# Attention with quadratic features on eight cores: GpSimd's key products in eight pieces, second rows by transfers, queries' transfers ahead of sums

### What does this kernel compute?

```python
def taylor_feature_map(x):                       # 16 features per head
    x2 = x[..., :, None] * x[..., None, :]
    off, diag = x2[..., IU, JU], jnp.square(x)   # pairs i < j
    return jnp.concatenate([ones, x / RRD, diag / (RD * R2), off / RD], axis=-1)
q, k, v = (heads of hidden_states @ W.T)         # 4 x 1024 x 128, 16 heads
q, k = taylor_feature_map(q), taylor_feature_map(k)
kv = jnp.cumsum(k[..., None, :] * v[..., :, None], axis=2)
y = jnp.einsum('bhtD,bhtdD->bhtd', q, kv)
denom = jnp.sum(q * jnp.cumsum(k, axis=2), axis=-1, keepdims=True) + EPS
return (y / denom) @ Wo.T
x = layernorm(x + attention(x)); x = layernorm(x + gated recurrence(x)); ...
```

### What does the change do?

GpSimd forms the products of the keys for one group in eight instructions of 272 elements in each partition in place of one of 2176 (except for group 0), and the two small instructions beside them, `factors` and `own_pairs`, come behind the products. The product that made `k_lo_second` on GpSimd (a mask of lower rows, `second`) goes; a memset once and four transfers for each unit take its place. SyncE issues the transfers of the queries' rows ahead of those of the sums. At the start the transfers that the first scores need come first, the first scores stand ahead of `sums_before(0)`, and VectorE's steps have a new order. VectorE's `divide`, `moments_step` and `normalise_step` move within the groups, and `one_over_deviation` with them.

```diff
+            def move_first_rows():
+                first, then = (lambda h: slice(STRIP * h, STRIP * h + HEAD_ROWS)), (lambda h: slice(STRIP * h + HEAD_ROWS, STRIP * (h + 1)))
+                q, k, moved = q_rows[0], k_rows[0], rows_moved
+                sp.wait_ge(low_done, rows_at("q", 0) + 1)
+                sp.wait_ge(high_done, high_to("q", 0) + 1)
+                for h in range(HPG):
+                    sp.dma_start(q[0][then(h), :].bitcast(F32), q_lo[first(h), :].bitcast(F32)).then_inc(moved, LOADED)
+                sp.wait_ge(low_done, rows_at("k", 0) + 1)
+                sp.wait_ge(high_done, high_to("k", 0) + 1)
+                for h in range(HPG):
+                    sp.dma_start(k[0][then(h), :].bitcast(F32), k[0][first(h), :].bitcast(F32)).then_inc(moved, LOADED)
+                sp.wait_ge(moved, FIRST_MOVES * LOADED)
+                for h in range(HPG):
+                    sp.dma_start(q[1][first(h), :].bitcast(F32), q_lo[then(h), :].bitcast(F32)).then_inc(moved, LOADED)
+                    sp.dma_start(k[1][first(h), :].bitcast(F32), k[1][then(h), :].bitcast(F32)).then_inc(moved, LOADED)
+
+            def move_second(n):
+                sp.wait_ge(low_done, rows_at("k", n) + 1)
+                if n >= 1:
+                    sp.wait_ge(scores_ready, scores_to(UNIT_GROUPS * n - 1, N_QUADS - 1))
+                else:
+                    sp.wait_ge(strips_ready, ZEROED)
+                for h in range(HPG):
+                    then = slice(STRIP * h + HEAD_ROWS, STRIP * (h + 1))
+                    sp.dma_start(k_lo_second[then, :].bitcast(F32), k_lo[n % 2][then, :].bitcast(F32)).then_inc(second_done, LOADED)
+
-            move_rows("q", 0)
-            move_rows("k", 0)
+            move_first_rows()
+            move_second(0)
...
             for g in range(N_GROUPS):
                 b, gi = divmod(g, GROUPS)
+                if g >= UNIT_GROUPS and g % UNIT_GROUPS == 0:
+                    move_second(g // UNIT_GROUPS)
+                for kind, n in next_rows(g):
+                    if kind == "q":
+                        move_rows(kind, n)
                 if g >= 1:
                     move_sums(keep, sp, g - 1, range(HPG), y_moved[(g - 1) % 2])
                 for kind, n in next_rows(g):
-                    move_rows(kind, n)
+                    if kind == "k":
+                        move_rows(kind, n)
...
             pe.wait_ge(c_in, CONSTANTS * LOADED)
-            sums_before(0)
             pe.wait_ge(const, 7)
             score(0, 0)
+            sums_before(0)
...
-            DIVIDED = (((), (2,), (5, 6), ()), ((), (3,), (7,), ()), ((), (4,), (), ()), ((0, 1), (), (), ()))
+            DIVIDED = (((), (1,), (5,), ()), ((), (2, 3), (6, 7), ()), ((), (4,), (), ()), ((0,), (), (), ()))
...
                 for b in next_batch(g, OUT_GROUP):
                     scan_inputs(b)
+                for b in normalised_batch(g):
+                    moments_step(b)
                 at(g, turn_in)
...
                 at(g, next_values)
+                for b in next_batch(g, OUT_GROUP):
+                    keys_again(b)
+                at(g, mask, 5)
+                for b in normalised_batch(g):
+                    normalise_step(b)
                 for n in DIVIDED[3][g % GROUPS]:
                     at(g, divide, n)
-                for b in next_batch(g, OUT_GROUP):
-                    keys_again(b)
-                for b in finished_batch(g):
-                    moments_step(b)
-                for b in normalised_batch(g):
-                    normalise_step(b)
-                at(g, mask, 5)
...
             low("q", 0)
             low("k", 0)
-            dve.wait_ge(values_out, 1)
-            dve.wait_ge(strips_ready, 3)
-            values_in(0)
-            keys_again(0)
             scan_inputs(0)
             dve.wait_ge(c_in, CONSTANTS * LOADED)
             nc.vector.tensor_copy(far_sums[:, :, :], far_sums_in[:, :, :]).then_inc(const, 1)
+            keys_again(0)
+            dve.wait_ge(values_out, 1)
+            dve.wait_ge(strips_ready, 3)
+            for g in range(GROUPS):
+                values_in(g)
             add_count(0)
-            for g in range(1, GROUPS):
-                values_in(g)
...
-            def second_rows(n):
-                ...
-                nc.gpsimd.tensor_scalar(k_lo_second[:, :], k_lo[n % 2][:, :].bitcast(F32), second[:, 0:1], None, ALU.mult).then_inc(second_done, 1)
+            nc.gpsimd.memset(k_lo_second[:, :].bitcast(F32), 0.0).then_inc(strips_ready, 1)
...
+            def pairs(g, first, shifts):
+                b, gi = divmod(g, GROUPS)
+                if g >= 1:
+                    pool.wait_ge(state_summed, 2 * g - 1)
+                terms = k_tok[b % 2][:, gi, :, 0:TERMS]
+                shifted = bass.AP(terms.tensor, terms.offset + 1 + first, [*terms.ap[:2], [1, shifts], terms.ap[2]])
+                here = slice(first * TERMS, (first + shifts) * TERMS)
+                nc.gpsimd.tensor_tensor(features[:, :, here].rearrange("p n (s f) -> p n s f", f=TERMS),
+                                        terms.rearrange("p n (a f) -> p n a f", a=1).to_broadcast([P, FAR_TILES * HPG, shifts, TERMS]), shifted, ALU.mult)
...
-            features_of(0)
-            pool.wait_ge(c_in, CONSTANTS * LOADED)
+            factors(0)
+            pairs(0, 0, SHIFTS)
+            own_pairs(0)
             for g in range(N_GROUPS):
                 b, gi = divmod(g, GROUPS)
-                if g % UNIT_GROUPS == 0:
-                    second_rows(g // UNIT_GROUPS)
+                if b >= 1 and gi == NORM_GROUP:
+                    one_over_deviation(nc, pool, rec, b - 1, slice(0, NT))
                 if g + 1 < N_GROUPS:
-                    features_of(g + 1)
-                if b >= 1 and gi == OUT_GROUP:
-                    one_over_deviation(nc, pool, rec, b - 1, slice(0, NT))
+                    for first in range(SHIFTS):
+                        pairs(g + 1, first, 1)
+                    factors(g + 1)
+                    own_pairs(g + 1)
```

More of the change, by code:

```diff
@@ L198, in attention @@
         far_bias = sb("far_bias", [P, 2])
-        second = sb("second", [P, 1])
         far_sums_in, far_sums = sb("far_sums_in", [P, 2, P]), sb("far_sums", [P, 2, P], F32R)
@@ L266, in attention @@
         ROW_MOVES = {"q": 2 * HPG, "k": 3 * HPG}
+        FIRST_MOVES, ZEROED = 2 * HPG, 4
         moves_to = lambda n: (n + 1) * sum(ROW_MOVES.values()) - HPG * (n >= 0)
@@ L273, in attention @@
         SCALE = 1.0 / (FEAT ** 0.5)
-        KEYS, CONSTANTS = 3, 7
+        KEYS, CONSTANTS = 3, 6
         rows_at = lambda kind, n: 2 * n + (n == 0) * (kind == "k") + (n > 0) * (kind == "q")
@@ L299, in turned_batch @@
             return (g // GROUPS - 2,) if g % GROUPS == TURN_GROUP and g >= 2 * GROUPS else ()
-        USERS = [("q", 0), ("k", 0), ("values", 0), ("tok", 0), ("before", 0), *(("quad", (0, 0, pair)) for pair in range(HPG // 2))]
+        USERS = [("q", 0), ("k", 0), ("values", 0), ("tok", 0), *(("quad", (0, 0, pair)) for pair in range(HPG // 2)), ("before", 0)]
         for g in range(N_GROUPS):
@@ L350, in _ @@
             sp.dma_start(far_bias[:, :], io["far_bias"]).then_inc(c_in, LOADED)
-            sp.dma_start(second[:, :], io["second"]).then_inc(c_in, LOADED)
             sp.dma_start(wv_strips[:, :, :], io["wv_strips"]).then_inc(c_in, LOADED)
@@ L362, in move_rows @@
                 rows, moved = (q_rows if kind == "q" else k_rows)[n % 2], rows_moved
-                before_this = moves_to(n - 1) + (ROW_MOVES["k" if n else "q"] if (kind == "q") == (n > 0) else 0)
-                if before_this:
-                    sp.wait_ge(moved, before_this * LOADED)
+                before_this = moves_to(n - 1) + (ROW_MOVES["k"] if kind == "q" else 0)
+                sp.wait_ge(moved, before_this * LOADED)
                 sp.wait_ge(low_done, rows_at(kind, n) + 1)
@@ L371, in move_rows @@
                         sp.dma_start(rows[1][first(h), :].bitcast(F32), q_lo[then(h), :].bitcast(F32)).then_inc(moved, LOADED)
[L372 to L376, removed]
                 else:
@@ L458, in score @@
                     pe.wait_ge(low_done, 2 * (unit + 1))
-                    pe.wait_ge(rows_moved, moves_to(unit) * LOADED)
+                    pe.wait_ge(rows_moved, (moves_to(unit) if g else FIRST_MOVES) * LOADED)
                     if g % UNIT_GROUPS:
-                        pe.wait_ge(second_done, unit + 1)
+                        pe.wait_ge(second_done, HPG * LOADED * (unit + 1))
                 to = 0
@@ L690, in low @@
                     if n >= 2:
-                        dve.wait_ge(second_done, n - 1)
+                        dve.wait_ge(second_done, HPG * LOADED * (n - 1))
                     to, scale, high = k_lo[n % 2], 1.0, k_rows[n % 2][0]
@@ L872, in _, with factors @@
             nc.gpsimd.tensor_scalar(padding, padding, keep["real"][:, 0:1], None, ALU.mult).then_inc(strips_ready, 1)
```

(32 more changed lines are left out.)

### What does the profiler show before the change?

How to read it: one execution, slowest core, us unless ns; L and a number is a source line. 1 busy time by engine, 2 the same in 40 slices (tenths; PEclk the granted TensorE clock), 3 DMA queues, 4 the chain that set the end, 5 groups by cost and what they waited for, 6 DMA issues and landing times. The chain is left out here.

```text
span 623.9 us, 12862 instructions; the slowest of 8 cores (611.3 to 623.9 us)
## 1 busy us (share of the span) xinstructions
PE 496.6 (80%) x4692; PEld 311.5 (50%) x4692; DVE 453.3 (73%) x910; ACT 415.6 (67%) x693; POOL 260.6 (42%) x251
## 2 busy tenths in 40 slices
PE   4378778878878887877887877899489999997765
PEld 2333435335345444344343444445368888885554
DVE  2545585477687579587478675875889999998575
ACT  2376669469559488558378666296369899886554
POOL 3521743343236245037144230020476776656424
PEclk9678989779889799889689999999779999998798
DMA  4651432132242133242033201800000000000000
GB/s 96 123 122 22 83 52 47 23 55 46 55 68 35 19 60 48 53 64 40 14 52 55 61 9 32 238 31 1 1 0 2 2 2 2 1 2 1 1 0 18
DMA packets 14160, 25.50 MB, mean 41 GB/s; under 512 B 5585, under 2 KB 8274, under 8 KB 13842
## 3 DMA queue, kind: packets, MB, share of 16 engines
q1 hardware_dynamic: 14066, 24.62, 20.7%
q10 hardware_dynamic: 32, 0.07, 0.1%
HBM read 9.99 MB, written 0.26 MB: 16 GB/s over the span
## 5 line engine op out<-in xcount | busy, mean ns | idle before, releaser
L627 ACT ACTIVATE att_probs<-att_slot,att_one 128x1024 f32<-128x1024 f32 x160 | 168.5, 1112 | 104.8 <-PE att_slot L467 103.5
L792 DVE SCALAR_TENSOR_TENSOR att_probs<-att_probs,att_causal 128x1024 f32<-128x1024 f32 (+1 forms) x80 | 125.8, 1579 | 29.9 <-ACT att_probs L627 29.8
L894 POOL TENSOR_TENSOR att_features<-att_k_tok 128x2176 f32<-128x2176 f32 x16 | 68.4, 4276 | 180.6 <-PE att_sums L498 180.6
L522 PE MATMUL att_sums<-att_probs,att_v_strips 128*32 128x256 f32 (+2 forms) x1280 | 86.8, 407 | 7.0 <-DVE att_probs L792 7.0
L467 PE MATMUL att_slot<-att_q_rows,att_k_rows 32*128 32x128 f32 (+2 forms) x640 | 54.8, 353 | 32.7 <-DMA att_q_rows<-att_q_lo 17.9
L467 PEld LDWEIGHTS att_slot<-att_q_rows,att_k_rows 32*128 32x128 f32 x640 | 35.7, 195 | 69.3 <-issue 42.5
L522 PEld LDWEIGHTS att_sums<-att_probs,att_v_strips 128*32 128x32 f32 x1280 | 35.7, 114 | 51.0 <-issue 39.7
L765 DVE TENSOR_TENSOR y_strips<-att_sums,att_before 128x512 f32<-128x512 f32 x32 | 22.0, 686 | 29.4 <-PE att_sums L522 29.4
L535 PE MATMUL att_sums<-att_probs,att_state 128*32 128x512 f32 x128 | 21.4, 744 | 21.3 <-DVE att_state L752 17.3
L627 ACT ACTIVATE att_probs<-att_slot,att_far_bias 128x1024 f32<-128x1024 f32 x32 | 33.9, 1110 | 5.8 <-PE att_slot L479 5.8
L128 POOL TENSOR_TENSOR rec_rstd<-rec_var_eps,rec_neg_half 128x8 f32<-128x8 f32 (+1 forms) x8 | 12.8, 1598 | 51.4 <-DVE rec_var_eps L121 51.4
(11 more groups left out here) (286 smaller groups left out, 1219.6 us busy)
## 6 DMA issues: line engine op xcount, KB each, us to landing
att_k_rows<-att_k_rows SPq DMA_DIRECT2D x92, 64.0 KB, 2.4
att_q_rows<-att_q_lo SPq DMA_DIRECT2D x64, 64.0 KB, 2.3
att_x_T<-in_xT SPq DMA_DIRECT2D x4, 512.0 KB, 4.2
rec_x_in_tok<-in_x SPq DMA_DIRECT2D x4, 512.0 KB, 4.8
num<-y_strips SPq DMA_DIRECT2D x63, 32.0 KB
den<-y_strips SPq DMA_DIRECT2D x63, 32.0 KB
mix_from_ck<-in_cm_kT SPq DMA_DIRECT2D x1, 1024.0 KB, 8.3
mix_from_cv<-in_cm_vT SPq DMA_DIRECT2D x1, 1024.0 KB, 12.2
```

Of the source, the lines that this page charges most:

```text
L522: mm = nc.tensor.matmul(sums[row_tiles[h], start:start + width], v_strips[:, tile, HPG * gi + h, :], of_quad(g, q)[:, h, to:to + width], s ...
L627: nc.scalar.activation(of_quad(g, q)[:, 2 * pair:2 * pair + 2, :], slot_of("quad", (g, q, pair))[:, :].rearrange("p (h c) -> p h c", h=2), ...
L792: nc.vector.scalar_tensor_tensor(diag, diag, 1.0, causal[:, None, :].to_broadcast([P, HPG * DIAGONALS[q], P]), ALU.add, ALU.mult).then_inc ...
L894: nc.gpsimd.tensor_tensor(features[:, :, 0:PAIRS].rearrange("p n (s f) -> p n s f", f=TERMS), terms.rearrange("p n (a f) -> p n a f", a=1) ...
```

### What were the times without the change?

| | |
|---|---|
| time, median of 3 runs | 630.58 us (626.65 to 648.46) |
| the profiled execution's own time | 625.69 us |
| its span on the slowest core (core 2) | 623.9 us |
| spans of all cores | 611.3 to 623.9 us |
| TensorE busy / VectorE / ScalarE / GpSimd | 80% / 73% / 67% / 42% |
| attention's stage on core 2 | the first 385 us |
| busy there from 64 to 385 us: TensorE, VectorE, ScalarE, GpSimd | 258.00, 228.53, 216.31, 122.03 of 321 us |
| granted TensorE clock from 64 to 385 us | 0.91 |

### What happened to the run time?

New time over old: 0.878, so faster.

The kernel takes 552.11 us (median of 4 runs, 550.25 to 553.61) against 629.66 us before (626.65 to 648.46): a ratio of 0.878, 95% interval 0.873 to 0.883. That is some 77 us, more than twice what was forecast.

The account below looks back on a forecast made before the run. The prediction took no engine as full in attention: TensorE's fixed order sets the pace, stopping where something comes late. Gains of 18, 15 and 4 us sum to 37, less 3 for new waits: 596 us forecast, range 580 to 612.

Parts of the forecast that it names:

- the queries' transfers: Attention loop: scores wait 17.9 us for these transfers behind eight transfers of sums; issuing them first gains 15 us.
- the stop before `add_far`: Attention loop: TensorE idles 21.3 us before `add_far`; with products in pieces the state comes earlier, gaining 18 us.
- the start: Before the loop: first scores run near 22 us, not 28.2, but undivided first product holds VectorE until about 26; gains 4.
- new waits: Attention stage: 3 us lost to ScalarE's squares and VectorE's masks, waits showing up once the others go.
- the hold of VectorE: Quad 3's mask, begun inside GpSimd's 4.29 us product, takes 3.92 us for 0.68; pieces hold it about 0.54 us.
- GpSimd's growth: GpSimd in each group: ten instructions take about 12 us, within a loop of 18 to 20.
- The feared blocking of the two engines by turns: Attention loop: pieces and VectorE's many instructions block each other, masks losing more in all than the one hold cost.
- the slower rival: Attention loop: masks lose more, products come too late for state sums; 2 us more per group, about 645 us; slower 0.03.

### Why the prediction fell short

The direction was right, and so were both stops that the forecast named; the size was not: 37 us less 3 were forecast, 77 came.

The main cause of the measured outcome is that two stops in TensorE's loop of groups went together: the one for the state, held up behind GpSimd's long product, and the one for the queries' transfers, held up behind those of the sums. Each had cost twice: once as a wait, and once more because matmuls behind it ran at the lower granted clock. Putting only the queries' transfers back behind those of the sums made core 5 take 592.6 us for 548.1: 22.5 us more idle time and 22.0 us longer busy time for the same 4692 matmuls. With TensorE kept busy by useless matmuls during that same wait it took 575.8, though it did 25.9 us more work. Putting only GpSimd's undivided product back raised the median span of cores 0 to 3 from 545.5 to 580.4 us.

**The sum had no term for the clock.** This is the step that failed: all 34 us of the forecast (18 for the stop before `add_far`, 15 for the queries' transfers, 4 for the start, less 3 for new waits) were waits, and it had nothing for the busy time of the same matmuls. Measured on core 2, busy time fell by 28.0 us, with the granted clock of the loop at 0.99 for 0.92. The trace of the kernel before had it in sight, in digits of 7 and 8 in its clock line and in the same projection of the keys on core 2 at two lengths:

```profile
257.31 1.99 PE L411 MATMUL att_slot<-att_x_T,att_wk_units 128*128 128x512 f32 x4
...
298.86 0.51 PE L467 MATMUL att_slot<-att_q_rows,att_k_rows 32*128 32x512 f32 x4 [3.15 <-DMA att_q_rows<-att_q_lo]
...
305.84 3.78 PE L411 MATMUL att_slot<-att_x_T,att_wk_units 128*128 128x512 f32 x4
```

The levels are 2.4 and 1.2 GHz; 3.78 against 1.99 is nearly their ratio. Behind the six waits for the queries' transfers that a projection follows it took 3.07 to 3.78 us three times and 1.98 or 1.99 three times. The Trainium skill, on the page TensorE: Matmul & The Clock Gate, section HAM oscillation, describes waits for data that leave the next burst of matmuls at half rate, again and again; these traces agree in part, with 3.15 us of waiting some way ahead of the 3.78, but not behind every wait: behind one of 4.39 us the projection took 1.99.

**The idle time itself was sized too small, but less so.** In the loop it fell by 40.3 us for the forecast's 30: the waits before `add_far` by 21.3 for 18, those for the queries' transfers by 17.1 for 15, and the 3 us of new waits did not come (TensorE's waits for a mask went from 7.0 to 4.7 us). In all it fell by 49.3.

**The two stops were priced one by one (18 and 15 us), and one by one they are worth neither.** In the kernel before, the pieces alone brought 4.4 us and the transfers' order alone 29.1, both together 56.2 (medians of the spans of cores 0 to 3). The pieces alone only made TensorE wait longer for the transfers (30.2 us for 15.2 on core 1), since the chain from the copy of the sums over sixteen transfers to the scores took 14.2 us where it was read in the kernel before, and GpSimd has no part in it. The order had to change first; in its presence the pieces are worth 27 us (590.7 to 563.6), and taken out of the kernel after they cost 34.9, where the old order of the transfers costs 44.5. So the queries' order is the larger cause, and the hold of VectorE the second; the forecast had them the other way round.

**The hold itself was read rightly.** The mask of quad 3 went from 3.92 to 0.88 us and all masks from 125.8 to 93.7 us, the stops at `add_far` from 21.3 us to none. The Trainium skill, page SBUF — State Buffer, section Who interferes with whom, says that a VectorE instruction with two inputs in SBUF and a GpSimd instruction that reads SBUF take turns by whole instructions; the trace agrees for the products (two inputs on either side), and a mask then waits for one piece (0.71 us, the median) at most. The 32 masks of 512 columns fell from 2.02 to 0.78 us on average, while the 48 of 1024 columns rose from 1.29 to 1.44.

**The start was sized too small**, 4 us for 8.1 (first scores at 28.21, then 20.09), since the forecast let the undivided first product hold the start until about 26 us, and the first scores didn't wait for it: they now stand ahead of the sums that need VectorE's scan. Idle time before the loop fell by 6.4 us.

**GpSimd's growth was sized too large**, 12 us for a group's ten instructions; they took 9.2 us (179.25 to 188.45), and the products never came late. The feared blocking of the two engines by turns was there, at 0.2 to 0.5 us for a mask begun beside the pieces, but all masks together lost less than the one hold had cost, so the slower rival didn't come about.

What stays open: the last 18 us between the kernel with both stops removed (563.6) and the kernel after (545.5). Some 8 are the start; the other 10 lie with VectorE's order and the second rows (TensorE's waits for a mask on core 1 were 15.6 us for 4.7) and weren't told apart. Why the clock falls behind some of the stops and not behind others of the same length stays open too.

### What carries over to other kernels?

Price a stop of TensorE as the wait plus what the next matmuls lose at the lower clock (here as much again as the wait): compare the same matmul's length behind a stop and elsewhere, and look at the clock line of the page before adding up idle time. When two waits sit in one loop, find the chain behind each; removing one may only lengthen the other, and removing both can bring far more than the sum (56.2 us for 4.4 and 29.1). In a queue that issues transfers in order, put those that the next matmuls need ahead of those that nobody waits for yet.

### What was not expected of the hardware?

Adding work made a kernel faster: in the kernel after with the queries' transfers late, 28 useless fp32 matmuls of 128 x 512 (25.9 us of TensorE, 56 records) took 16.8 us off the span of core 5 (592.6 to 575.8), since they ran where TensorE would have stood still and the clock stayed up (0.99 for 0.92 between 42 and 320 us).

VectorE wasn't held to the end by every long GpSimd instruction. In the kernel before two masks ran at their usual length while GpSimd made the second rows with a one-input product:

```profile
246.15 2.84 POOL L879 TENSOR_SCALAR att_k_lo_second<-att_k_lo,att_second 128x1024 fp32r<-128x1024 f32 x1
...
247.33 2.35 DVE L792 SCALAR_TENSOR_TENSOR att_probs<-att_probs,att_causal 128x1024 f32<-128x1024 f32 x2
```

Two masks of 1024 columns in 2.35 us are 1.18 each, as long as alone (1.22), though the first began inside GpSimd's 2.84 us. By the rule cited above from the Trainium skill, page SBUF — State Buffer, the first mask would have waited for the end of that instruction, at 248.99; the measurement differs and decides, for this instruction. The two engines weren't free of each other beside it, though. Where a mask was already running when the same GpSimd product began, both took longer than alone:

```profile
109.30 1.44 DVE L792 SCALAR_TENSOR_TENSOR att_probs<-att_probs,att_causal 128x1024 f32<-128x1024 f32 x1
109.64 3.93 POOL L879 TENSOR_SCALAR att_k_lo_second<-att_k_lo,att_second 128x1024 fp32r<-128x1024 f32 x1
...
110.87 2.05 DVE L792 SCALAR_TENSOR_TENSOR att_probs<-att_probs,att_causal 128x1024 f32<-128x1024 f32 x1
```

GpSimd's 3.93 us for 2.84 fit a wait for the end of the first mask (109.64 to 110.74, then 2.84); the second mask took 2.05 us for 1.22, yet was over at 112.92, before GpSimd at 113.57. What it is in the two kinds of product that makes the difference wasn't tried.
